# Recutting the stages of a two-layer kernel: which group's work stands beside which

## What was changed

Two new kinds of stage take the place of the two old ones. `h1(s, c, f, a)` runs the 16 recurrence steps of group s, and between them the channel mixing, queries, keys and values of group c, the output projection of group f and the input norm and first product of group a. `h2(g, c, a)` runs the 16 attention steps of group g, and between them the group norm and mixer output of group c and the ten mixing products and the value, key, receptance and decay products of group a. A group now goes through seven stages, and there are twelve, all written out without a loop. `vst`, `sc` and `PTs` get buffers of their own, the difference and the exponentials of the softmax are made in place in four `sc` buffers, and the parts of the values lie in `cb` and `xc`. The PSUM banks are dealt out anew: the ten mixing products go through two banks in place of four. The key tiles are all made by ScalarE, the group norm's scale and shift go from VectorE to ScalarE, and its reciprocal root to GpSimd. The arithmetic of the results stays.

The core of the diff (buffers and banks, VectorE's stages, the order of stages, TensorE's stages):

```diff
+        vst = [es.enter_context(nc.sbuf_tensor(f"vst{i}", [NPART * PQ, Q, T], bf16)) for i in range(2)]
+        sc = sb("sc", [P, 4, 8, L])
+        PTs = sb("PTs", [P, 2, 8, L])
...
-        vst = [xn[:, :, :].rearrange("p t e -> p (t e)").bitcast(bf16).rearrange("p (q n) -> p q n", n=T),
-               xs[:, :, :, :].rearrange("p h b l -> p (h b l)")[:, 0:2 * T].bitcast(bf16).rearrange("p (q n) -> p q n", n=T)]
...
-        KEY, XA, H1, TD1, TD2, VB, KB, RB, GTB, UB = (
-            (2, 3), (0, 1), (0, 1), 2, (3, 0), (1, 2), (3, 0), (1, 2), (3, 0), 1)
-        VAL, OTB, VAR, W1B, SPR, WOB, XB, FKB, FRB, FVB, HTB, QB = (
-            6, (4, 5), 7, (4, 5), 6, (4, 5), (6, 7), (4, 5), (6, 7), (4, 5), (6, 7), (4, 5))
+        XB, FKB, FRB, FVB, KEY = ((2, 3),) * 5
+        OTB, W1B, XA, HTB, QB = ((4, 5),) * 5
+        UB, GTB, H1, VAL = 6, 6, 6, 6
+        VAR, SPR, WOB = 7, 7, 7
+        MIXB = (0, 1, 0, 1, 1, 0, 1, 1, 1, 0)
+        VB, TD1, TD2, KB, RB = (0, 1), 0, (0, 0), (1, 7), (0, 1)
...
-        XXX = [(1, 0), (2, 0), (0, 0), (3, 0), (1, 1), (0, 1), (2, 1), (3, 1), (4, 0), (4, 1)]
+        XXX = [(2, 0), (1, 0), (2, 1), (1, 1), (0, 0), (3, 0), (0, 1), (3, 1), (4, 0), (4, 1)]
...
+                sp.wait_ge(p_vr, g * NST)
...
+            def h1(s, c, f, a):
                 for t in range(NST):
...
+                    if f is not None and t < 4:
+                        averages(f, NST - 4 + t)
+                    if s is not None:
+                        recur(s, t)
+                    if t == 0 and s is not None:
+                        bonus(s)
+                    if t == 1 and c is not None:
+                        dve.wait_ge(p_q, c * 2)
+                        dve.wait_ge(ld_vst, min(c + 2, G) * 96)
+                        state_row(1, c, xc, 0)
+                    if t in (1, 2) and c is not None:
+                        shift(1, c, t - 1, cb, xc)
+                        mix(1, c, t - 1, oc[:, t - 1, :].rearrange("p (b l) -> p b l", l=L), cb, xc, "fk", d_mixc)
+                    if t == 3 and c is not None:
+                        for h in range(2):
+                            mix(1, c, h, sq[:, h, :].rearrange("p (b l) -> p b l", l=L), cb, xc, "fr", d_mixc)
+                    if t == 5 and s is not None:
+                        bonus_values(s)
+                    if t in (6, 7) and f is not None:
+                        residual(f, t - 6, W1B[t - 6])
+                    if t == 7:
+                        if f is not None:
+                            moments(2, f)
+                        if s is not None:
+                            gate(s, 0)
+                    if t in (8, 9) and c is not None:
+                        feed_forward(c, t - 8)
+                    if t == 9 and s is not None:
+                        gate(s, 1)
+                    if t in (10, 11) and a is not None:
+                        input_mix(a, t - 10)
+                    if t == 15 and c is not None:
+                        value_tiles(c)
...
+            def h2(g, c, a):
+                for t in range(NST):
+                    if g is not None:
+                        if t >= 4:
+                            averages(g, t - 4)
+                        maxima(g, t)
+                    if c is not None:
...
+                        if t == 9:
+                            mixer_out(c, 0)
+                        if t == 10:
+                            mixer_out(c, 1)
+                            moments(1, c)
                     if a is not None:
...
+                        if t == 0:
+                            scaled_shift(a, 0)
+                            scaled_shift(a, 1)
+                        if t == 1:
+                            scaled_shift(a, 2)
+                        if t == 2:
+                            scaled_shift(a, 3)
+                        if t == 3 and a == 0:
+                            center_value_weights()
+                        if t in (6, 7, 8):
+                            scaled_shift(a, t - 2)
+                        if t == 8:
+                            value_rest(a)
+                        if t in (10, 11, 12):
+                            scaled_shift(a, t - 3)
+                        if t == 13 and a + 1 < G:
+                            next_moments(a + 1)
+                        if t == 15:
+                            center_states(a)
...
+            h1(None, None, None, 0)
...
+            h2(None, None, 0)
+            h1(0, None, None, 1)
+            h2(None, 0, 1)
+            h1(1, 0, None, 2)
+            h2(0, 1, 2)
+            h1(2, 1, 0, 3)
+            h2(1, 2, 3)
+            h1(3, 2, 1, None)
+            h2(2, 3, None)
+            h1(None, 3, 2, None)
+            h2(3, None, None)
...
+            def h1(s, c, f, a):
+                for t in range(NST):
+                    if s is not None:
+                        spread(s, t)
                     if f is not None:
...
+                        if t < 2:
+                            turn_probs(f, NST - 2 + t)
+                        if t < 3:
+                            values(f, NST - 3 + t)
+                    if t == 0 and c is not None:
+                        if f is not None:
+                            pe.wait_ge(d_ms, f * NST + NST)
+                        turn(c, as_tokens(oc), XB, p_xT[1], a_xn[1])
...
+                    if t == 5 and c is not None:
+                        pe.wait_ge(d_mixc, c * 4 + 4)
+                        for i in range(2):
+                            pe.wait_ge(a_rk, c * 2 + i + 1)
+                            tokens(FRB[i], tok(sq, i), "Wfr", p_fr)
+                    if t == 6:
+                        if s is not None:
+                            gather(s, 0)
+                        if f is not None:
+                            for h in range(2):
+                                project_half(f, h, W1B[h])
+                        if s is not None:
+                            pe.wait_ge(d_uv, s * 2 + 2)
+                            full(GTB, "Wg", xm[4], 0, p_g)
+                    if t == 7 and c is not None:
+                        pe.wait_ge(a_kk, c * 2 + 2)
+                        for i in range(2):
+                            pe.wait_ge(a_tr, c * 2 + i + 1)
+                            tokens(FVB[i], tok(cb[:, :, :, :].rearrange("p h b l -> p h (b l)"), i), "Wfv", p_fv)
...
+            def h2(g, c, a):
+                for t in range(NST):
+                    if g is not None:
+                        if t % 2 == 0:
+                            scores(g, t)
+                        if t >= 2:
+                            turn_probs(g, t - 2)
+                        if t >= 3:
+                            values(g, t - 3)
                     if c is not None:
...
+                        if t == 1:
+                            gather(c, 3)
...
+                    if a is not None:
+                        if t == 0:
+                            if a == 0:
+                                pe.wait_ge(ld_w, 64)
+                            pe.wait_ge(a_h1, a * 2 + 2)
+                            pe.wait_ge(d_a, a * NST)
+                            small_product(a, 0)
+                            small_product(a, 1)
+                        if t == 1:
+                            pe.wait_ge(d_tj, a * 10 + 1)
+                            small_product(a, 2)
+                        if t == 2:
+                            pe.wait_ge(d_tj, a * 10 + 2)
+                            small_product(a, 3)
+                        if t in (3, 4):
...
+                            full(VB[t - 3], "Wv", xm[2], t - 3, p_v)
+                        if t == 5:
+                            pe.wait_ge(d_xm, a * 4 + 4)
+                            pe.wait_ge(a_v, a * 2 + 1)
+                            channels(as_time(bank[TD1][P - DD:P, :]), lambda kh: W("td1", kh), lambda kh: xm[1][:, kh, :, :], p_td1)
+                        if t == 6:
+                            pe.wait_ge(a_v, a * 2 + 2)
+                            small_product(a, 4)
+                        if t == 7:
+                            pe.wait_ge(a_hw, a + 1)
+                            small_product(a, 5)
+                            pe.wait_ge(d_tj, a * 10 + 5)
+                            small_product(a, 6)
...
+                        if t == 11:
+                            pe.wait_ge(d_tj, a * 10 + 8)
+                            small_product(a, 8)
+                        if t == 12:
+                            pe.wait_ge(a_ew, a * 2 + 2)
+                            small_product(a, 9)
...
+                            full(KB[0], "Wk", xm[0], 0, p_k)
```

More of the change, by code:

```diff
@@ L130, in xattn_kernel @@
         x3 = sb("x3", [P, NT, E])
+        vst = [es.enter_context(nc.sbuf_tensor(f"vst{i}", [NPART * PQ, Q, T], bf16)) for i in range(2)]
+        sc = sb("sc", [P, 4, 8, L])
+        PTs = sb("PTs", [P, 2, 8, L])
         zt = xmx
         ew = xmx
```

(225 more changed lines are left out.)

866 lines of the change are left out of this document (328 added, 538 removed).

## What the kernel has to compute

```python
xm = xa[:, :, None] + sx[:, :, None] * (maa_stack + xxx)      # five mixes: k, w, v, r, g
w = jnp.exp(-jnp.exp(time_decay + jnp.tanh(xw @ td_w1) @ td_w2)).reshape(b, l, h, s_)
r, k, v = (xr @ Wr.T), (xk @ Wk.T), (xv @ Wv.T)               # each reshaped to heads
g = jax.nn.silu(xg @ Wg.T)
def step(s, rkvw):
    r_t, k_t, v_t, w_t = rkvw
    a = k_t[..., :, None] * v_t[..., None, :]
    out = jnp.einsum('bhi,bhij->bhj', r_t, u * a + s)
    s = a + w_t[..., :, None] * s
    return (s, out)
...
x1 = x + og * g @ Wo.T                                        # og: out, normalised per head
rr = jax.nn.sigmoid(xr2 @ Wfr.T)
kk = jnp.square(jax.nn.relu(xk2 @ Wfk.T))
x2 = x1 + rr * (kk @ Wfv.T)                                   # channel mixing
...
scores = jnp.einsum('bkgld,bksd->bkgls', q, k) * scale + mask # layer two, q from x2, k and v from ctx
attn = jax.nn.softmax(scores, axis=-1)
out = jnp.einsum('bkgls,bksd->bkgld', attn, v)                # then @ Wo, + x2, layer norm
```

## The kernel as it stood

| | before |
|---|---|
| median of 3 runs | 625.46 us (621.41 to 630.62) |
| profiled execution, its time / its span | 630.02 us / 628.2 us |
| TensorE (PE) busy | 503.2 us, 80% |
| VectorE (DVE) busy | 412.9 us, 66% |
| GpSimd (POOL) / ScalarE (ACT) busy | 244.8 us, 39% / 216.3 us, 34% |
| chain of waits, by engine | PE 42%, issue 24%, DVE 16%, POOL 11% |

### Profiler output for the unedited kernel

One profiled execution on the slowest core, in us unless ns is written; L12 is line 12 of the kernel. 1 busy time (PEld: TensorE's weight loads), 2 busy tenths in 40 slices (PEclk: granted clock), 3 DMA queues, 4 the chain that ended last, 5 costly groups with the idle time before them and its releaser, 6 DMA issues.

```text
span 628.2 us, 7573 instructions
## 1 busy us (share of the span) xinstructions
PE 503.2 (80%) x2424; PEld 292.1 (46%) x2424; DVE 412.9 (66%) x763; ACT 216.3 (34%) x381; POOL 244.8 (39%) x256
## 2 busy tenths in 40 slices
PE   1697458799698989899788999899588988487983
PEld 0232004436255645536255565436255556354772
DVE  2446996882598865883498875883598844353861
ACT  3033023254223435146232436065124333143541
POOL 1033552233265540137265550248166530144552
PEclk9978557799857688899957679899776688788985
DMA  8302001001000010001100010102000000100000
GB/s 318 129 1 50 1 5 65 2 18 33 1 0 1 2 55 1 34 1 50 68 1 2 1 55 0 33 17 67 33 0 0 0 17 0 34 1 33 3 2 33
DMA packets 9358, 18.33 MB, mean 29 GB/s; under 512 B 1328, under 2 KB 5744, under 8 KB 9328
## 3 DMA queue, kind: packets, MB, share of 16 engines
q1 hardware_dynamic: 8240, 14.56, 7.3%
q10 hardware_dynamic: 1088, 3.41, 1.5%
HBM read 12.72 MB, written 2.10 MB: 24 GB/s over the span
## 4 chain that ended last, share of the span: by engine, by line
PE 42%; issue 24%; DVE 16%; POOL 11%; ACT 3%; DMA 1%; POOLq 0%; SPq 0%; DVEq 0%; ACTq 0%
PE bank L922 15%; PE bank L932 9%; POOL xm L350 7%; PE bank L1010 4%; DVE SA L694 4%; POOL SA L344 3%; PE bank L1125 2%; PE bank L988 2%; PE bank L943 2%; DVE SA L689 2%; DMA rowt<-rows 1%; PE bank L998 1%; PE bank L915 1%; DVE xm L723 1%; PE bank L1118 1%
## 5 line engine op out<-in xcount | busy, mean ns | idle before, releaser
L344 POOL TENSOR_TENSOR SA<-SA,rT 128x512 f32<-128x512 f32 x64 | 81.1, 1268 | 129.5 <-DVE SA L694 129.5
L694 DVE TENSOR_TENSOR_SCAN SA<-wS,SA 128x512 f32<-128x512 f32 x64 | 90.4, 1413 | 2.5
L1010 PEld LDWEIGHTS bank<-Vd,xm 128*128 128x128 f32 x512 | 75.5, 225 | 32.2 <-issue 28.1
L1010 PE MATMUL bank<-Vd,xm 128*128 128x18 f32 x512 | 76.5, 285 | 10.5 <-DVE On L737 9.8
L463 ACT ACTIVATE xm<-xm 128x512 f32<-128x512 f32 x64 | 40.3, 630 | 118.8 <-POOL xm L350 118.8
L988 PE MATMUL bank<-kd,qd 32*64 32x256 f32 x512 | 50.0, 521 | 33.4 <-DVE xm L723 22.4
L350 POOL TENSOR_TENSOR xm<-xm,nmx 128x512 f32<-128x512 f32 x64 | 66.6, 1041 | 25.1 <-DVE nmx L728 19.7
L328 POOL TENSOR_TENSOR xm<-tj,xs 128x512 f32<-128x512 f32 x24 | 27.7, 1177 | 108.9 <-DVE tj L674 86.5
L922 PE MATMUL bank<-xm,Wt 128*128 128x512 f32 (+1 forms) x144 | 67.3, 608 | 2.8 <-DVE tj L674 2.8
L998 PE MATMUL bank<-Ct,xm 128*128 128x128 f32 x256 | 53.3, 346 | 0.0
L723 DVE TENSOR_TENSOR xm<-bank,mt 128x512 f32<-128x512 f32 x64 | 43.0, 673 | 14.6 <-PE bank L988 14.6
(11 more groups left out here) (125 smaller groups left out, 756.9 us busy)
## 6 DMA issues: line engine op xcount, KB each, us to landing
xt<-x SPq DMA_DIRECT2D x5, 512.0 KB, 3.3
ct<-ctxT SPq DMA_DIRECT2D x4, 512.0 KB, 3.2
hid<-x SPq DMA_DIRECT2D x4, 512.0 KB, 3.3
Wt<-wpack ACTq DMA_DIRECT2D x1, 1856.0 KB, 15.8
out<-x SPq DMA_DIRECT2D x3, 512.0 KB, 2.6
Wt<-wpack ACTq DMA_DIRECT2D x1, 1024.0 KB, 9.9
mt<-mask SPq DMA_DIRECT2D x8, 128.0 KB, 2.8
xn<-sx SPq DMA_DIRECT2D x8, 128.0 KB, 3.0
```

Source lines behind the costliest of these rows:

```text
L344: eng.tensor_tensor(at, at, rT[:, (t // Q) % 2, :, :], MUL).then_inc(q_pr, 1)
L694: eng.tensor_tensor_scan(at.rearrange(fl), wS[:, h, :, :].rearrange(fl), at.rearrange(fl), 0.0, MUL, ADD).then_inc(d_sc, 1)
L1010: m = mm(bank[OB][:, 18 * i:18 * i + 18], PTs[:, t % 2, 2 * i:2 * i + 2, :].rearrange("p k s -> p (k s)"), Vd[:, bb, i, :, :].rearrange("p ...
```

## Expected

Neither old stage kind left much idle on its fuller engine (TensorE or VectorE), so only better balance could pay. Fill 137, full stages 305 and drain 135 gave 577 us of span against 628; predicted 575 us, range 538 to 615.

## On the chip

The edit cost 18.6% of the run time.

The changed kernel takes 743.65 us (median of four, 742.76 to 744.82) where the kernel before took 628.0 us beside it: 1.186 times as long, 95% interval 1.176 to 1.197, that is 116 us slower. 575 us was predicted. The kernel before was timed anew beside every run and some of its executions fall in a slower state, so the ratios and intervals given here go by fast executions alone.

A forecast was written before the change was run, and what follows sets the result against it.

The forecast's parts named there:

- a fill of 137: Start of the span: 58, plus 44 for the lone recurrence with the next group's input, plus 35 for half a mixing stage.
- five full stages: Middle of the span, A B A B A: 305 us, a pair taking 124 us against 139 before.
- stage A: Recurrence beside channel mixing: VectorE's 33 us for 16 steps plus 21.5, together 55 us, taken as 57.
- stage B: Attention beside mixing products: TensorE's 39 us of attention plus 32, half a mixing stage, is 71, taken as 67.
- a drain of 135: End of the span: 50 for attention with the last mixer output, 26 for channel mixing, 59 for attention alone.
- the arithmetic stays the same and only moves between stages: Whole kernel: the change moves unchanged arithmetic between stages and adds one stage pair to the depth.
- half of an old 52 us stage: Term of the drain: 26 us, for half of the 52 us stage.
- at a better clock: TensorE in attention beside mixing products: 71 us of work taken as 67; TensorE ran at 0.68 beside recurrence and attention before.
- a way in which the kernel could end slower: Program order with mixing products through two banks: one late step stalls both chains, about 655 us; slower given 0.10.

## Looking back

### Why the prediction of a gain was wrong

The forecast was 575 us, from a sum of stage lengths: a fill of 137, five full stages of 57 (stage A, recurrence beside channel mixing) and 67 us (stage B, attention beside mixing products), 305 together, and a drain of 135. 743.65 was measured. Of the 169 us between them, some 62 are one operation that the sum did not price, and some 106 are stages that were longer than the sum had them.

**The main cause of the slowdown: the sum had no term for the group norm's root, which the change moves to GpSimd as a power of a 128x128 tile.** The forecast said that the arithmetic stays the same and only moves between stages, so this move stood at nothing. The power takes 20.74 us, four times. Before, VectorE's reciprocal took 0.953 and ScalarE's square root 0.309 us, with two table loads of 1.283. Lines of the kernel before (least, median and greatest ns):

```profile
L770 DVE RECIPROCAL vi<-vs x4: 953/953/953, 107.5 to 527.2; 128x128 f32<-128x128 f32 x4
L515 ACT ACTIVATE rg<-vi x4: 309/309/310, 108.5 to 528.2; 128x128 f32<-128x128 f32 x4
```

With this one operation put back the changed kernel took 681.2 us, 62.5 less of the 116 lost; put alone into the kernel before it cost 61.5 (688.49 against 627.03). The two agree, so the price hardly depends on the stages around it. In the new stages it stops everything because the spreading products need the root on TensorE, and the next attention step's subtraction stands behind it on GpSimd. The trace of the kernel before had the price on small tiles, in the norms whose root was a power on GpSimd already:

```profile
L314 POOL TENSOR_TENSOR rs<-rs,mhalf x14: 707/1017/1340, 6.4 to 620.8; 128x4 f32<-128x4 f32 x12, 128x2 f32<-128x2 f32 x2
```

The two tiles of two columns took 0.71 us and those of four 1.02 in the median, next to 1.27 for a plain product of 512 columns on the same engine. That is 0.155 us a column, by which an estimate for 128 columns comes to some 20 us: enough to stop the sum. The two lengths of the power now measured, 10.53 us for 64 columns and 20.74 for 128, give 0.16 us a column. The Trainium skill, "GPSIMD Engine Reference", section "Performance versus the Vector engine", puts GpSimd's two-input add at about twice VectorE's time; the plain products here agree (1.27 us on GpSimd, 0.67 on VectorE for nearly the same tile), and the power, at 20.74 us against 0.953 for the reciprocal that it replaces, is far outside that ratio.

**The second step that failed: the sizes of the stages.** With the root put back the recut alone still takes 54 us more than the kernel before (1.086 times as long, 1.075 to 1.097), where the forecast had it gain 50. Its trace, term by term:

| term of the sum | forecast, us | measured, us |
|---|---|---|
| fill | 137 | 163 |
| five full stages, A B A B A | 305 (57 and 67) | 353 (61, 79, 66, 84, 63) |
| drain, three stages | 135 (50, 26, 59) | 162.6 (59, 40, 63.6) |
| span | 577 | 678.6 |

- All three terms were too small, the full stages by 48 us, the fill by 26, the drain by 28. The load of work in stage A was read rightly (VectorE 56.2 us in the second, against 55 forecast), but a full engine's load was taken for a stage's length plus 2 us. In that stage of 66 us VectorE waited 6.7 us for TensorE's spreading of the values. That such waits come from weaving two groups' steps into one program order is argued and not shown.
- In the drain the forecast took half of an old 52 us stage, 26, for the channel mixing. Alone it took 40 us, with TensorE busy 34.76.

The kernel before had long stages too, so the loss against it lies elsewhere. Cutting each span at the first scan of the last group shows where. The kernel before, then the kernel with the root put back, in windows (start and end, length, busy us and instructions of TensorE, its weight loads, VectorE, ScalarE and GpSimd, clock, DMA):

```profile
0.00:448.90 448.90, 365.92 (x1549) 197.24 (x1549) 303.52 (x543) 153.33 (x272) 170.71 (x175) 0.82 0.11 37
448.90:628.20 179.30, 137.25 (x875) 94.85 (x875) 109.39 (x220) 62.96 (x110) 74.13 (x81) 0.78 0.03 11
```

```profile
0.00:453.50 453.50, 361.15 (x1407) 181.32 (x1408) 294.24 (x479) 149.91 (x261) 168.13 (x158) 0.80 0.10 33
453.50:678.60 225.10, 184.21 (x1011) 131.41 (x1009) 129.21 (x252) 82.20 (x140) 87.40 (x94) 0.75 0.04 14
```

- Up to that scan nothing is won: 453.5 against 448.9 us, where the forecast's sum had 137 + 305 - 57 = 385.
- From that scan to the end there are four stages in place of three: 225.1 against 179.3, 46 us more. The forecast had 192 there (57 + 50 + 26 + 59).

That four last stages cost more than three is read from the traces; no run with a shorter drain was made. The other operations that change engine (key tiles, scale and shift to ScalarE) were not put back one by one either; a key tile took 0.78 us on either engine.

**The third step: "at a better clock" for stage B.** The forecast added up 71 us of work for TensorE there and took 67, since the clock would be better. Measured were 71.55 and 76.68 us of work in stages of 79 and 84 us. The mixing products had run at a granted clock of 0.97 in a stage of their own; in the second stage B the mean was 0.76, with 0.50 (1.2 GHz in place of 2.4) for some 20 us behind one wait of 1.42 us. With products that nothing uses put into TensorE's waits the stage went from 84 to 73.6 us at 0.93, and the kernel from 681.2 to 662.85, although it did more. The Trainium skill, "TensorE: Matmul & The Clock Gate", Part 1, says that "the default state is throttled, and activity releases the throttle"; the trace agrees in so far as more products raised the mean clock over the span from 0.782 to 0.837, while the 20 us at half clock in which TensorE was busy throughout do not follow from that sentence alone. With these products the last group's first scan comes at 437.9 us, 11 before the old kernel's, and the 224.3 us from there to the end eat it up.

**What held.** The forecast named a way in which the kernel could end slower: each engine works in program order, so one late step stalls both chains. That is what happened, but the late step was the power, which the forecast did not name, and not the two banks of the mixing products, for which it gave 655 us: before these products TensorE stood idle for only 4.4 us in all with the root put back. That 655 lies nearer to the 681.2 with the root put back than the forecast does is in part luck: its stages of 69 and 88 us are longer than measured, and its fill and drain were as short as the forecast's.

### What to carry to other kernels

Price every operation that changes its engine, however small it looks in the diff, by a row of the same function on that engine, and scale it by columns: here one line cost 62 us of 628. When a software pipeline is made deeper, sum the fill and drain stages one by one: here, with four groups, 46 us more behind the last group's first scan undid what a better steady state could give. Look at the clock of a stage before moving products into it: here the mixing products went from 0.97 to 0.76 with the move.

### What was not expected of the hardware

- GpSimd's power is some 60 times dearer a column than its product: 0.16 us against 1.27/512 = 0.0025.
- TensorE stayed at half clock for some 20 us in which it was busy throughout, behind a wait of 1.42 us; and products that nothing uses, put into its waits, shortened a stage in which TensorE was already busy for 77 of 84 us, by 10 us.
- The same products raised the clock in the last stages too, from 0.75 to 0.81, and the time there hardly fell (224.3 us against 225.1).
